# A transformer layer whose softmax denominators get a semaphore of their own, with the reciprocal three maxima later

## What was changed

The loads of denominators and numerators, which counted up one semaphore, get one each. VectorE's reciprocal waits for the denominators alone and stands at (2, 2) in every step, where it stood at (1, 4) while the step had scores of its own. GpSimd's product of numerators and reciprocals waits for the numerators by their own semaphore and stands at (3, 1), where it stood at (2, 4). The order in which SyncE issues the transfers stays as it was.

```diff
-        s_nd = sems("numer_denom_loaded", STACK)
+        s_den = sems("denominators_loaded", STACK)
+        s_num = sems("numerators_loaded", STACK)
...
                     sp.dma_start(denom[:], heads_dram[prev.buf][:, D, :].rearrange("h (c t) -> h c t", c=D))\
-                      .then_inc(s_nd[prev.buf], 16)
-                    sp.dma_start(numer[:], heads_dram[prev.buf][:, 0:D, :]).then_inc(s_nd[prev.buf], 16)
+                      .then_inc(s_den[prev.buf], 16)
+                    sp.dma_start(numer[:], heads_dram[prev.buf][:, 0:D, :]).then_inc(s_num[prev.buf], 16)
...
-                        if (g, v) == ((2, 4) if b.exists else (3, 2)) and prev.exists:
+                        if (g, v) == ((3, 1) if b.exists else (3, 2)) and prev.exists:
 
                             wait_apart(pool, s_rl[prev.buf], 16 * (prev.round + 1), s_passed_pool)
-                            wait_apart(pool, s_nd[prev.buf], 2 * 16 * (prev.round + 1), s_passed_pool)
+                            wait_apart(pool, s_num[prev.buf], 16 * (prev.round + 1), s_passed_pool)
...
-                        if (g, m) == ((1, 4) if b.exists else (2, 2)) and prev.exists:
-
-                            dve.wait_ge(s_nd[prev.buf], 2 * 16 * (prev.round + 1))
+                        if (g, m) == (2, 2) and prev.exists:
+
+                            dve.wait_ge(s_den[prev.buf], 16 * (prev.round + 1))
                             dve.reciprocal(rden[:], denom[:]).then_inc(s_rd, 1)
```

## What the kernel has to compute

```python
def attn(hidden_states, ...):                       # (16, 512, 128)
    q_lat = jnp.einsum('bthd,hdl->bthl', Q, q_to_latent)
    logits = jnp.einsum('bthl,bsl->bhts', q_lat, latent_k) / math.sqrt(l)
    logits = jnp.where(causal[None, None], logits, jnp.float32(-1e+30))
    attn = jax.nn.softmax(logits, axis=-1)
    ctx_lat = jnp.einsum('bhts,bsl->bhtl', attn, latent_v)
    heads = jnp.einsum('bhtl,hld->bthd', ctx_lat, v_up)
    return heads.reshape(b, t, h * d) @ Wout.T

x = layernorm(x + attn(x, ...))
x = layernorm(x + experts(x, ...))                  # top 2 of 8, gated with silu
```

## Where the time went without the edit

| what | value |
|---|---|
| median of 3 runs | 1209.02 us (1204.34 to 1212.87) |
| the profiled execution's own time | 1211.37 us |
| its span | 1209.5 us |
| PE busy | 873.6 us (72%) |
| DVE busy | 722.3 us (60%) |
| ACT busy | 596.0 us (49%) |
| POOL busy | 541.7 us (45%) |
| granted TensorE clock, mean | 0.85 |

### Its profile

The page is one execution under the profiler, slowest core; times in us unless marked ns, Lnnn a source line. Parts: engine busy times, 40 slices in busy tenths (PEclk is TensorE's granted clock), DMA queues, the critical chain, the costliest instruction groups (busy, mean ns, idle before and its releaser), DMA issues. The chain is left out here.

```text
span 1209.5 us, 23945 instructions
## 1 busy us (share of the span) xinstructions
PE 873.6 (72%) x7455; PEld 442.4 (37%) x7456; DVE 722.3 (60%) x1753; ACT 596.0 (49%) x1355; POOL 541.7 (45%) x706
## 2 busy tenths in 40 slices
PE   3467867866878768669686787889229999999900
PEld 1223323433334334333343333422116666666600
DVE  2566666866767767667676676742235555555455
ACT  1115645646646456455464554555015555555537
POOL 3103323553545435445455354455434555555661
PEclk9958988988989889798897887876559999999955
DMA  3434257254263352542625426111212222222295
GB/s 95 87 73 107 64 144 177 67 129 104 65 142 89 96 128 64 121 112 65 136 62 127 101 57 141 34 33 41 54 49 72 71 74 73 73 73 70 63 251 166
DMA packets 116059, 113.27 MB, mean 94 GB/s; under 512 B 23531, under 2 KB 101869, under 8 KB 112896
## 3 DMA queue, kind: packets, MB, share of 16 engines
q1 hardware_dynamic: 107520, 95.16, 34.1%
q0 software_dynamic: 8448, 16.93, 4.2%
HBM read 59.13 MB, written 52.63 MB: 92 GB/s over the span
## 5 line engine op out<-in xcount | busy, mean ns | idle before, releaser
L703 ACT ACTIVATE probs<-score 128x512 f32<-128x512 f32 x640 | 363.1, 598 | 342.4 <-PE score L517 338.1
L841 DVE TENSOR_REDUCE part_max<-maxs 128x8 f32<-128x1024 f32 x320 | 388.3, 1218 | 157.3 <-PE maxs L569 154.4
L447 POOL TENSOR_SCALAR_AFFINE_SELECT probs<-probs 128x512 f32<-128x512 f32 (+1 forms) x320 | 175.5, 549 | 408.6 <-ACT probs L703 405.1
L542 PE MATMUL maxs<-k_stack,q_stack 48*128 48x512 bf16 (+3 forms) x1024 | 225.3, 325 | 138.6 <-DVE part_max L841 107.3
L517 PE MATMUL score<-q_stack,k_stack 51*128 51x512 bf16 (+3 forms) x1024 | 257.3, 322 | 16.4 <-ACT probs L703 10.7
L594 PE MATMUL attn<-probs,v_aug 128*32 128x512 f32 (+3 forms) x2048 | 228.2, 523 | 4.9 <-DVE heads_out L855 2.8
L1092 POOL DMA_INDIRECT expert_results<-res,res_to x136 | 133.7, 983 | 120.9 <-DVE res_to L1221 101.5
L542 PEld LDWEIGHTS maxs<-k_stack,q_stack 48*128 48x128 bf16 x1024 | 72.3, 97 | 314.9 <-DVE part_max L841 159.0
L567 PE MATMUL maxs<-ahead,rows_of 64*128 64x256 bf16 (+1 forms) x640 | 158.8, 268 | 0.0
L465 POOL DMA_INDIRECT expert_rows<-image,row_i x128 | 127.7, 998 | 43.1 <-issue 29.0
L1128 PE MATMUL psH<-w,rowsT 128*128 x272 | 141.3, 601 | 4.9 <-ACT rowsT L1172 4.1
(11 more groups left out here) (153 smaller groups left out, 1027.7 us busy)
## 6 DMA issues: line engine op xcount, KB each, us to landing
parts_q<-q_parts SPq DMA_DIRECT2D x96, 128.0 KB, 2.4
parts_k<-k_parts SPq DMA_DIRECT2D x96, 128.0 KB, 3.0
q_stack<-parts_q SPq DMA_DIRECT2D x32, 384.0 KB, 6.1
k_stack<-parts_k SPq DMA_DIRECT2D x32, 384.0 KB, 6.2
rows<-expert_rows SPq DMA_DIRECT2D x136, 65.0 KB
ya<-expert_results SPq DMA_DIRECT2D x32, 256.0 KB, 5.4
heads<-heads_out SPq DMA_DIRECT2D x64, 72.0 KB
x<-_attn_hidden_states_dram SPq DMA_DIRECT2D x16, 256.0 KB, 3.0
```

Of the source, the lines that this page charges most:

```text
L447: pool.affine_select(out=blocks, in_=blocks, compare_op=ALU.is_ge, fill=0.0, base=0, pattern=pattern, channel_multiplier=-1).then_inc(s_tr ...
L542: pe.matmul(bank[:, c0:c0 + P * (i + 1)], qs[lo:lo + MAX_ROW, HP * g + pr, P * i:P * i + P], ks[lo:lo + MAX_ROW, HP * g + pr, 0:P * (i + 1 ...
L703: act.activation(probs[:, g % 2, k, :], score[:, k % 2], ACT.Exp).then_inc(s_exp, 1)
L841: dve.tensor_reduce(part_max[:, kind, :, at:at + 4], maxs[:, (g * MB + m) % 2].rearrange("p c (i t) -> p c i t", t=P), AX.X, ALU.max)\
```

## Forecast, written ahead of the run

The prediction took the k stack's load as TensorE's next gate, with a slow restart behind it. 12 batches at about +0.7 us (+8 us), less about 5 us for one late batch, made +3 us: 1212 us, range 1192 to 1230.

## On the chip

Run time went up by 0.74%.

| what | before | changed |
|---|---|---|
| median | 1208.09 us (1198.65 to 1215.41, 16 runs) | 1216.51 us (1209.0 to 1220.86, 16 runs) |
| ratio, with its 95% interval | 1 | 1.0074 (1.0053 to 1.0094) |
| span of the traced execution | 1209.5 us | 1210.3 us |

The change makes the kernel 0.7% slower, about 9 us. The traced execution of the changed kernel is one of its quicker ones (1212.08 us) and that of the kernel before one of its longer ones (1211.37 us), so the two spans show less of the difference than the medians do.

A forecast was written before the change was run, and what follows sets the result against it.

The forecast's parts named there:

- The wait at the reciprocal goes: VectorE before the reciprocal, 6.6 us in the step read: denominators load first, place three maxima later, so little or no wait.
- TensorE runs into the wait for the k stack: Start of the fourth quad: TensorE waits some 6 us for the k stack's load instead of for the maxima.
- The slack that the step gives back: Time each batch has before the k stack is needed, the gain per batch: taken as 0.5 us.
- The slow restart costs 1 to 1.3 us per step: Behind the k stack's wait TensorE restarts at clock 0.50, where work paces the batch: 1 to 1.3 us lost per batch.
- The chain to the k stack keeps its pace, and the scatters that now meet its load cost a few tenths: From stored q parts to k stack nothing waits for the reciprocal; scatters meeting the k load cost a few tenths us per batch.
- The later places cost nothing: Reciprocal's store issued only after the k stack, product needed only at the fourth quad's eighth unit: no cost expected.
- One late step keeps its gain, 5 us: One late batch without a further stack to load gains its hole: about -5 us.
- The sum: 12 batches at about +0.7 us make +8 us; one late batch takes off about 5 us: +3 us in all.

## Looking back

### Why the prediction was right, and where a step of it was not

**The measured outcome.** The prediction was 1212 us with a range of 1192 to 1230, and no change beyond 1% as the likeliest case; measured were 1216.51 us against 1208.09, ratio 1.0074. The main cause is that the removed wait uncovered another: TensorE waited 101.1 us for VectorE's maxima before, held by the reciprocal, and waits 102.4 us for the load of the k stack after. With the stack's load moved up (and fed from other data), the changed kernel took 1159.42 us, ratio 0.961, and the hole shrank from 102.4 to 40.6 us. That the kernel got slower, and not merely no faster, comes from two losses of like size in each step: 0.65 us more behind the gate, where the restart at the low clock now falls, and 0.54 us more on the way to the load of the k stack. The first is shown by a run: with GpSimd's product back at its old place, 34 matmuls whose result nobody reads, put into each hole to keep TensorE busy, took the kernel from 1.0091 to 0.9941 of the kernel before. What makes the second is open.

**The wait at the reciprocal goes.** Right. It was 88.7 us in 16 steps and is 3.9 us in four. The later place does most of it: with the reciprocal alone put back to its old place, waiting for the denominators only, VectorE still waited 78.3 us. Three maxima later the denominators are there.

**TensorE runs into the wait for the k stack.** Right in mechanism, with 7.9 us per step where some 6 were expected. It was read from one line of the trace before, in which TensorE, having just lost 6.75 us to the reciprocal, still waited 0.61 us for the stack. That line was not typical: TensorE's matmuls waited for the stack in three steps only, 1.4 us in all. The slack that the step gives back was put at 0.5 us. Measured, the way from the load's issue to TensorE's transpose of the row maxima, just behind the stack's first use, fell from 8.66 to 8.01 us, so 0.65; but only 0.16 of it lay before the first use (7.05 to 6.89 us), and the rest was TensorE's wait for VectorE's row maxima behind it. The size came out near by luck.

**The slow restart costs 1 to 1.3 us per step.** Right in mechanism. In the changed kernel the clock is 0.50 on average in the 3 us behind the transpose, where it was 0.95. Keeping it up (0.94), with the product back at its old place, took 1.15 us from the step of 49.65 us and brought the time down by 1.5%. Held against the kernel before, the way from the transpose to the next store of q parts grew by 0.65 us, so what the change itself added is below the forecast. The kernel before restarts at 0.50 too, behind its own hole; filling that hole was not tried. A first try with 28 matmuls per hole let the clock fall to 0.64 all the same and gained 0.4% at the most likely value, with an interval that left it open; it took the fuller hole to show it. The trace, with the clock at 0.50 behind the hole in each of the 13 steps, agrees with the Trainium skill, page "TensorE: Matmul & The Clock Gate", section "HAM oscillation — how this bites in real kernels": it describes loops in which each wait for a load lets the clock drop, so that each next stretch starts slow, and where this is paid every time round and not once. That section of the Trainium skill reckons the price as the time at the low clock times one half; by it the estimate is about 3.8 us per step here (7.6 us at the low clock from 3 us ahead of the transpose to 6 us behind it). Keeping the clock up gave back 1.15 us, so the measurement decides. Part of the 7.6 us lay in the hole itself; how the rest divides no run shows.

**The chain to the k stack keeps its pace, and the scatters that now meet its load cost a few tenths.** This step failed. The chain did not keep its pace: between the store of the q parts and the load of the k stack it took 0.54 us more (17.91 to 18.45 us). The scatters are not the reason, for with them moved behind the load it was still 18.39. About half of it is SyncE's wait for the k parts to be stored: 26.4 us in 13 steps before, 30.2 changed, 30.4 with the late scatters, 25.3 with only the reciprocal put back; but with only the product put back it was 28.5, with the way as long (18.53). So the longer way goes with the place of the reciprocal. That transfers slow down because the other engines now work beside them would fit, but was not tried, and the cause stays open.

**The later places cost nothing.** Right for the reciprocal: it was done at 497.6 us and SyncE took its store up at 500.13. For the product only half right. With the product put back the ratio was 1.0091 beside 1.0089, no difference. But with the clock up there (the reciprocal alone put back), TensorE waited 12.6 us in 12 steps for the product, where the changed kernel waited 3.2 us in two. So the slow restart hides a wait of the later product; what that wait costs in time is not shown, as that kernel's ratio of 1.0045 (0.9993 to 1.0097) leaves it open.

**One late step keeps its gain, 5 us.** Not shown, and the term was probably set too high. From the last store of q parts to the last load of denominators the changed kernel took 126.0 us, and 129.2 in a second traced execution, instead of 131.9. But with the reciprocal alone put back, and so with this wait in place, it took 127.8, in the midst of the two. The last long wait before the reciprocal, 5.74 us, stood in a step that still has a k stack to load; in the three steps without one the waits were only 1.74, 1.60 and 3.19 us.

**The sum.** 12 steps at +0.7 us less 5 us made +3. The prediction's own terms (0.5 us gained, 1 to 1.3 lost, a few tenths more) give 0.7 to 1.1 us a step, so it took the low end. The steps measured +0.61 and +0.67 us (7.3 and 8.0 us over 12) in two traced executions, made up of 0.65 gained, 0.65 lost behind the transpose and 0.54 lost ahead of the load, and the timed difference is about 9 us. So the sum per step was near, with its parts sized differently, and the total came out above +3 most likely by the 5 us taken off for the late step. The traces vary too much in that last stretch to prove this.

### What to carry to other kernels

Before a wait on one engine is priced, look in the same trace for the next wait of the engine that it holds up: a wait of a few tenths for a load, just behind a hole of 7 us, can mean that the load stands nearly level with the hole and will take its place. Read it in every step and not in one: here it stood in three of 13. Moving a hole is not neutral even where its length stays: here the work behind it restarted at the low clock (0.50), so a hole should stand where the work behind it has slack. To find what a removed wait could be worth, take the next gate away on both kernels, and to price the clock, fill the hole until the rows show that the clock stays up; the filler that left the last 2 us empty tested little here.

### What the runs showed that I had not expected

- Filling the hole with matmuls whose result nobody reads made the changed kernel not just as fast as the kernel before but faster, 0.9941 (0.9911 to 0.997), with the product back at its old place.
- Taking one gate away can cost at the other: loaded early, the stack made the numerators land 6.1 us after issue instead of 4.7, and the kernel before became 1.85% slower.
- The stores of the k parts kept SyncE waiting 2.3 us per step in the changed kernel and 2.0 before, with the same transfers in the same order on its queue.
